# Attention steps of an adaLN block: who issues the six transfers of the row maxima

## The chip, the cores and the metric

One Trainium2 chip, one of its cores. The metric is device time in microseconds (us) for one launch of the whole kernel, the median of several executions.

## The reference

A transformer block with adaptive layer norm on x of 4 batches x 512 tokens x 128 channels: modulation from c, a layer norm, 16-head attention with low-rank projections and a rotary part (head size 8), a residual with a gate, a second layer norm, and an expert-choice mixture of 8 experts. What matters here is the attention:

```python
attn = jnp.einsum('bhqd,bhkd->bhqk', query, key) / scale
attn = jax.nn.softmax(attn, axis=-1)
out = jnp.einsum('bhqk,bhkd->bhqd', attn, value)
```

The scale is sqrt(144) = 12. With 4 batches and 16 heads there are 64 pairs of a batch and a head, each with a 512 x 512 score matrix. The rest (norms, projections, top-k routing, expert matmuls, scatter-add) lies before and after.

## The kernel before, in words

The attention works in NS = 16 steps (numbered 0 to 15 here), each for 4 heads: two at a time on the two halves of the partitions, two one after the other. A score matrix is computed twice. The first time it has queries on partitions, VectorE takes the maximum of each row, negated (`maxima`, line 791). The second time it has keys on partitions, and the negated row maximum is added inside the matmul by three extra contraction rows of the query operand EQ: the maximum is split in three bf16 parts, and EK holds ones in the rows that meet them. ScalarE then only takes exp (line 603).

The maxima of a step travel a chain: VectorE's `mx` is transposed on TensorE (`max_turn`, line 1134), ScalarE copies it to `mxn` (`max_out`, line 573), GpSimd splits it into `mxp`, 16 partitions x 3 parts x 128 (`max_parts`, lines 426 to 433, semaphore s_parts), and **six DMA transfers** of 2 KB put it into rows 48 to 50 and 112 to 114 of EQ (`load_max`, lines 279 to 286). Each gathers 8 partitions of 128 numbers into one row of 1024. The operands themselves are loaded from DRAM by `load_group` (line 277), four transfers of 96 KB each: two for MK and two for MQ (first pass), or two for EK and two for EQ (second pass). Each of the four operands has two slots, for even and odd steps. The semaphore l_e[slot] counts 160 a step: 4 x 16 of the group and 6 x 16 of the maxima; TensorE waits for it ahead of the first second-pass matmul of a step (`exp_unit`, line 1140), and GpSimd before it overwrites mxp (line 423).

**Sync's queue** holds all of this in one order. Its step s waits for the first-pass matmuls of step s+1 (s_mx), issues the MK and MQ loads of step s+3, waits for the second-pass matmuls of step s-1 (s_sc), issues the EK and EQ loads of step s+1, waits for s_parts and issues the six transfers of step s+1. So a step of Sync is 14 issues.

**TensorE's queue** (step, lines 1244 to 1257) runs eight rounds n = 0 to 7 a step: one first-pass unit of step s+2, two second-pass units of step s (`exp_unit`), and half a chunk of the product with the values of step s-1 (`weigh`, line 1162). `max_turn(s + 1)` stands in round 1 and `out_turn` (the transposes of the output, line 1175) in round 4. The second-pass units go through PSUM banks 4, 5 and 7: unit n waits until n-2 exps of the step are done for n > 4, so TensorE is at most three units ahead of ScalarE. The last two steps have other banks, (4, 5) in turn, and step 14 has pieces of the output projection beside it.

**ScalarE's queue** (step, lines 588 to 604) has 16 exps of 128 x 512 a step; ahead of exp 0 stands the copy of the output of step s-2 (`out_copy`, line 580) and ahead of exp 2 the copy `max_out(s + 1)`. It issues no DMA at all.

Of the kernel before, what the change touches and what calls it, by code (L numbers as in the profile page):

```python
# [29 lines left out]
PR = 8 * len(PART_Q)  # L30
# [10 lines left out]
def build(nc, t, out):  # L41
# [11 lines left out]
    with ctx:  # L53
        def sb(name, shape, dt=fp32):
            return ctx.enter_context(nc.sbuf_tensor(name, shape, dt))

        def sem(name):
            return ctx.enter_context(nc.semaphore(name))
# [34 lines left out]
        MQ, EK, MK, EQ = (sb(n, [128, 2, 2, L], bf16) for n in ("MQ", "EK", "MK", "EQ"))  # L93
        mx = sb("mx", [128, 2, 16])
        mxn, mxr = (sb(n, [16, 128]) for n in ("mxn", "mxr"))
        mxp = sb("mxp", [16, 2, 3, 128], bf16)
# [31 lines left out]
        def flat(buf, letters):  # L128
# [67 lines left out]
        l_e = [sem(f"l_e{u}") for u in range(2)]  # L196
        s_mx, s_mxd, s_mt, s_mn, s_pp, s_parts = (
            sem(n) for n in ("s_mx", "s_mxd", "s_mt", "s_mn", "s_pp", "s_parts"))
# [34 lines left out]
        def _(sp):  # L233
# [20 lines left out]
            def store_parts(b, u):  # L254


                for buf, dram, order, done, w in ((kp, ks_dram, PART_K, s_kl, w_k),
                                                  (qp, qs_dram, PART_Q, s_ql, w_q)):
                    sp.wait_ge(done, b + 1)
                    places = dram[b].rearrange("j a d h t -> (a d h) j t")  # L260
                    for p in range(3):
                        at = [j for j in range(len(order)) if order[j] == p]
                        step = at[1] - at[0] if len(at) > 1 else 1
                        sp.dma_start(
                            places[:, at[0]:at[-1] + 1:step, :],
                            buf[:, u, p, :].unsqueeze(1).to_broadcast([128, len(at), L])).then_inc(w[u], 16)

            def load_group(s, kbuf, qbuf, slot, done):

                for buf, part in ((kbuf, ks_dram), (qbuf, qs_dram)):  # L270
                    for half in range(2):
                        if isinstance(s, int):
                            src = part[s // 4:s // 4 + 1, :, half, :, 2 * (s % 4):2 * (s % 4) + 2, :]
                        else:
                            src = part[ds(s // 4, 1), :, half, :, ds((s % 4) * 2, 2), :]
                        rows = slice(64 * half, 64 * half + PR)
                        sp.dma_start(buf[rows, slot], src.rearrange("o j d i t -> (o j) d (i t)")).then_inc(done, 16)  # L277

            def load_max(s, slot):

                sp.wait_ge(s_parts, s + 1)
                for half in range(2):
                    for p in range(3):
                        r = 64 * half + PR + p
                        sp.dma_start(EQ[r:r + 1, slot].rearrange("p i q -> p (i q)"),  # L285
                                     mxp[8 * half:8 * half + 8, slot, p, :]).then_inc(l_e[slot], 16)

            def step(s, u, more_max=True, more=True):
                if more_max:
                    sp.wait_ge(s_mx, 8 * (s + 2))  # L290
                    load_group(s + 3, MK, MQ, 1 - u, l_m[1 - u])
                if more:
                    if not (isinstance(s, int) and s == 0):
                        sp.wait_ge(s_sc, 16 * s)
                    load_group(s + 1, EK, EQ, 1 - u, l_e[1 - u])
                    load_max(s + 1, 1 - u)

            store_parts(0, 0)

# [8 lines left out]
            store_parts(3, 1)  # L308
            sp.wait_ge(s_mx, 8)
            load_group(2, MK, MQ, 0, l_m[0])  # L310
            load_max(0, 0)
            for u in range(2):
                sp.wait_ge(w_k[u], 16 + 96)
                sp.wait_ge(w_q[u], 16 + 96)
            step(0, 0)
            step(1, 1)
            with sp.Fori(1, NS // 2 - 2) as it:
                step(it * 2, 0)
# [203 lines left out]
        def _(act):  # L522
# [45 lines left out]
            def max_out(s):  # L568

                act.wait_ge(s_mt, s + 1)  # L570
                if not (isinstance(s, int) and s == 0):
                    act.wait_ge(s_parts, s)
                nc.scalar.activation(mxn[:], ps[0:16, 7, 0:128], ACT.Copy).then_inc(s_mn, 1)  # L573

            def out_copy(s):

                act.wait_ge(s_pv, s + 1)
                if not (isinstance(s, int) and s == 0):
                    act.wait_ge(s_ot, s)
                nc.scalar.activation(osb[:], ps[:, 6, :], ACT.Copy).then_inc(s_oe, 1)  # L580

            def gates_out(b):

                act.wait_ge(s_gl, b + 1)
                cols = slice(b * TC * NE, (b + 1) * TC * NE)
                nc.scalar.activation(ge[:, cols], ps[:, 1, cols], ACT.Exp, scale=-1.0).then_inc(s_ge, 1)

            def step(s, u, prev=True, more_max=True, last=False, banks=EXP_BANKS):

                for n in range(16):  # L590
                    if n == 0 and prev:
                        out_copy(s - 2)
                    if n == 2 and more_max:
                        max_out(s + 1)
                    if n == 9 and last:
                        out_copy(14)
                    if n in (7, 13) and last:
                        gates_out(n // 8)
                    i, kc, half = n // 8, (n // 2) % 4, n % 2
                    if n == 0 and not (isinstance(s, int) and s < 2):  # L600
                        act.wait_ge(s_pv, s - 1)
                    act.wait_ge(s_sc, 16 * s + n + 1)
                    nc.scalar.activation(PT[:, u, 2 * i + half, kc, :], ps[:, banks[n], :], ACT.Exp,  # L603
                                         scale=SCALE).then_inc(s_ex, 1)

            max_out(0)
            max_out(1)
            step(0, 0, prev=False, more_max=False)
            step(1, 1, prev=False)
            with act.Fori(1, NS // 2 - 1) as it:  # L610
                step(it * 2, 0)
                step(it * 2 + 1, 1)
            step(14, 0, banks=(4, 5) * 8)
            step(15, 1, more_max=False, last=True, banks=(4, 5) * 8)
            out_copy(15)
            gates_out(2)

# [834 lines left out]
```

## Time and profile before

| | us |
|---|---|
| median of 3 executions | 458.95 (457.51 to 459.10) |
| the profiled execution | 458.01 |
| its span in the profile | 456.2 |
| TensorE busy | 329.2 (72%) |
| VectorE busy | 282.7 (62%) |
| ScalarE busy | 200.0 (44%) |
| GpSimd busy | 160.6 (35%) |
| mean granted TensorE clock | 0.827 |

The 1.8 us between the span and the execution's own time lie outside what the profile covers. Busy shares are means over unlike stages: projections until about 77 us, attention until about 275 us, routing until about 340 us, experts to the end.

In the rows further down a time line gives the start in us from the start of the span, the duration in us, engine, line of the kernel, operation, output<-input and the count; brackets give the idle time before and what ended it. "SPq" is Sync's queue of DMA issues, and a row of it is the time that the issue holds the queue, not the transfer. The clock granted to TensorE stands as a share of full speed, 2.4 GHz.

### The profile page before, as it was taken

The page shows a single profiled execution, that of the slowest core. Times are in us where ns is not written, and L with a number is a line of the kernel's source. Part 1 is how long each engine was busy: PE and PEld are TensorE (multiplying, and loading weights), DVE is VectorE, ACT ScalarE, POOL GpSimd, SP SyncE. Part 2 cuts the span into 40 slices and gives each one's busy share as a digit, 9 for nine tenths or more (in the row PEclk, how much of TensorE's full clock was granted, in tenths as well). Part 3 has the DMA queues.
Part 4 walks back from the last instruction along what each step waited for, and adds up shares of the span by engine and source line. Part 5 has one row for each costly group of instructions (what it writes and reads, how often), then busy time and mean ns, then how long its engine had stood idle before and what let it go on. Part 6 is the DMA issues. An engine that isn't in the chain of part 4 may idle for free.

```text
span 456.2 us, 7631 instructions
## 1 busy us (share of the span) xinstructions
PE 329.2 (72%) x2319; PEld 148.8 (33%) x2319; DVE 282.7 (62%) x569; ACT 200.0 (44%) x377; POOL 160.6 (35%) x188
## 2 busy tenths in 40 slices
PE   4898535898899889898899989511155999662740
PEld 3452101223223323133234455310124567431530
DVE  4988988778879869588796741478782234121210
ACT  1523411778778768587797742010030342221110
POOL 2408741041111111111111440300036688888772
PEclk9999855589889989799899986755566899988785
DMA  8204573212222222212211500000513465554331
GB/s 245 58 0 138 192 267 114 79 56 69 64 70 70 70 70 70 64 57 63 73 59 36 164 1 1 23 1 0 166 37 83 115 130 119 105 111 75 47 29 17
DMA packets 37795, 36.60 MB, mean 80 GB/s; under 512 B 5648, under 2 KB 28944, under 8 KB 37776
## 3 DMA queue, kind: packets, MB, share of 16 engines
q1 hardware_dynamic: 31632, 29.94, 21.4%
q0 software_dynamic: 6144, 6.43, 8.6%
q8 instruction: 9, 0.15, 0.1%
q14 instruction: 10, 0.08, 0.1%
HBM read 24.56 MB, written 11.60 MB: 79 GB/s over the span
## 4 chain that ended last, share of the span: by engine, by line
PE 28%; SPq 21%; POOL 17%; DVE 13%; issue 12%; DMA 5%; ACT 2%; DVEq 0%; ACTq 0%; POOLq 0%
SPq L277 13%; POOL out L498 9%; PE ps L1162 8%; SPq L285 8%; POOL ex L487 5%; PE ps L1148 4%; PE ps L1126 4%; DVE mx L791 3%; DVE big L905 3%; PE ps L1336 2%; DMA EQ<-mxp 2%; DMA out<-big,idx 1%; PE ps L1215 1%; PE ps L1368 1%; PE ps L1175 1%
## 5 line engine op out<-in xcount | busy, mean ns | idle before, releaser
L791 DVE TENSOR_REDUCE mx<-ps 128x2 f32<-128x1024 f32 x128 | 149.3, 1218 | 27.9 <-PE ps L1126 27.3
L603 ACT ACTIVATE big<-ps 128x512 f32<-128x512 f32 x256 | 138.9, 596 | 53.0 <-PE ps L1148 50.5
L1162 PE MATMUL ps<-big,VA 128*32 128x256 f32 (+1 forms) x960 | 87.7, 439 | 0.8 <-ACT osb L580 0.8
L1148 PE MATMUL ps<-EQ,EK 51*128 51x512 bf16 x256 | 60.5, 422 | 15.8 <-DMA EQ<-mxp 12.9
L1126 PE MATMUL ps<-MK,MQ 48*128 48x512 bf16 x256 | 57.8, 447 | 16.4 <-DVE mx L791 14.1
L498 POOL DMA_INDIRECT out<-big,idx x32 | 50.3, 1572 | 13.2 <-issue 8.8
L487 POOL DMA_INDIRECT ex<-rows,idx x32 | 34.1, 1066 | 56.4 <-DVE idx L1014 43.2
L649 ACT ACTIVATE big<-ps,b1c 128x512 f32<-128x512 f32 x32 | 22.0, 687 | 63.1 <-PE ps L1336 63.1
L1336 PE MATMUL ps<-big,w1s 128*128 128x512 f32 x64 | 36.3, 689 | 1.2 <-DVE big L977 0.8
L417 POOL COPY VA<-Vall 128x128 f32 (+1 forms) x16 | 4.6, 288 | 92.5 <-PE ps L1162 92.5
L1126 PEld LDWEIGHTS ps<-MK,MQ 48*128 48x128 bf16 x256 | 12.4, 96 | 67.0 <-DVE mx L791 47.1
L1162 PEld LDWEIGHTS ps<-big,VA 128*32 128x32 f32 x960 | 19.6, 111 | 39.2 <-issue 34.8
L1148 PEld LDWEIGHTS ps<-EQ,EK 51*128 51x128 bf16 x256 | 20.7, 96 | 33.9 <-issue 15.1
L1368 PEld LDWEIGHTS ps<-w2s,big 128*128 128x128 f32 x256 | 29.3, 192 | 6.3 <-issue 4.6
L1368 PE MATMUL ps<-w2s,big 128*128 128x128 f32 x256 | 30.2, 276 | 0.9 <-ACT big L649 0.9
L977 DVE COPY big<-ps 128x512 f32<-128x512 f32 x8 | 5.5, 691 | 38.0 <-PE ps L1325 38.0
L426 POOL CAST mxp<-mxn 16x128 bf16<-16x128 f32 x16 | 4.5, 283 | 58.2 <-ACT mxn L573 41.3
L1025 DVE TENSOR_TENSOR big<-ps,b2r 128x256 f32<-128x256 f32 x16 | 6.8, 424 | 28.6 <-PE ps L1368 28.6
L1325 PE MATMUL ps<-ident,ex 128*128 128x128 f32 x32 | 6.4, 335 | 22.4 <-DMA ex<-rows,idx 22.4
L1310 PE MATMUL ps<-big,same_e 128*128 128x3 f16 x15 | 2.8, 187 | 24.5 <-DVE big L905 24.5
L640 ACT ACTIVATE big<-ps 16x64 f32<-16x64 f32 (+1 forms) x2 | 0.5, 266 | 44.1 <-PE ps L1350 44.1
L1336 PEld LDWEIGHTS ps<-big,w1s 128*128 128x128 f32 x64 | 12.7, 224 | 13.9 <-issue 10.0
(162 smaller groups left out, 399.9 us busy)
## 6 DMA issues: line engine op xcount, KB each, us to landing
MK<-k_parts SPq DMA_DIRECT2D x32, 96.0 KB
MQ<-q_parts SPq DMA_DIRECT2D x32, 96.0 KB
EK<-k_parts SPq DMA_DIRECT2D x32, 96.0 KB
EQ<-q_parts SPq DMA_DIRECT2D x32, 96.0 KB
w1s<-in_w SPq DMA_DIRECT2D x8, 256.0 KB, 2.7
w2s<-in_w SPq DMA_DIRECT2D x8, 256.0 KB, 3.1
k_parts<-big SPq DMA_DIRECT2D x4, 384.0 KB, 3.2
q_parts<-big SPq DMA_DIRECT2D x4, 384.0 KB, 3.7
```

The costliest lines, as they stand in the source:

```text
L277: sp.dma_start(buf[rows, slot], src.rearrange("o j d i t -> (o j) d (i t)")).then_inc(done, 16)
L285: sp.dma_start(EQ[r:r + 1, slot].rearrange("p i q -> p (i q)"), mxp[8 * half:8 * half + 8, slot, p, :]).then_inc(l_e[slot], 16)
L487: pool.indirect_dma_start(out=ex[:, e % 2, c, :], out_offset=None, in_=rows_dram, in_offset=bass.IndirectOffsetOnAxis(ap=idx[:, e, c:c + 1 ...
L498: pool.indirect_dma_start(out=out_rows, out_offset=bass.IndirectOffsetOnAxis(ap=idx[:, e, c:c + 1], axis=0), in_=ys[:, e % 2, c, :], in_of ...
L603: nc.scalar.activation(PT[:, u, 2 * i + half, kc, :], ps[:, banks[n], :], ACT.Exp, scale=SCALE).then_inc(s_ex, 1)
L649: nc.scalar.activation(hid[:, u, f, :], ps[:, 1 + f, :], ACT.Gelu, bias=bias).then_inc(s_gelu, 1)
L791: nc.vector.tensor_reduce(mx[:, u, :].rearrange("p (h a) -> p h a", h=2)[:, :, n], ps[:, max_bank(u, n):max_bank(u, n) + 2, :], AX.X, ALU.max,
L1126: ins = mm(ps[:, max_bank(u, n) + half, :], MQ[rows, u, i, qc * 128:(qc + 1) * 128], MK[rows, u, i, :], start=True, stop=True)
L1148: mm(ps[:, banks[n], :], EK[rows, u, i, kc * 128:(kc + 1) * 128], EQ[rows, u, i, :], start=True, stop=True).then_inc(s_sc, 1)
L1162: ins = mm(ps[32 * j:32 * j + 32, 6, cols], VA[:, u, kc, j, :], PT[:, u, j, kc, cols], start=kc == 0 and not cols.start, stop=kc == TC - 1 ...
L1336: mm(ps[:, 1 + f, :], w1s[:, u, f * 128:(f + 1) * 128], exT[:, u, :], start=True, stop=True).then_inc(s_up, 1)
L1368: ins = mm(ps[:, 5 + h, at * 128:(at + 1) * 128], hid[:, u, f, c * 128:(c + 1) * 128], w2s[:, u, f, :], start=f == 0, stop=f == FC - 1)
```

## The change

Sync no longer issues the six transfers. ScalarE does: between max_out(0) and max_out(1) for step 0, and in each step s from 0 to 14, ahead of its exp number 6, for step s+1. The wait for s_parts moves with them. Sources, targets, sizes and the semaphore that they raise stay as they are.

```diff
@@ block.sync
-            def load_max(s, slot):
-
-                sp.wait_ge(s_parts, s + 1)
-                for half in range(2):
-                    for p in range(3):
-                        r = 64 * half + PR + p
-                        sp.dma_start(EQ[r:r + 1, slot].rearrange("p i q -> p (i q)"),
-                                     mxp[8 * half:8 * half + 8, slot, p, :]).then_inc(l_e[slot], 16)
-
@@ step of sync
                     load_group(s + 1, EK, EQ, 1 - u, l_e[1 - u])
-                    load_max(s + 1, 1 - u)
@@
             load_group(2, MK, MQ, 0, l_m[0])
-            load_max(0, 0)
@@ block.scalar
+            def load_max(s, slot):
+
+                act.wait_ge(s_parts, s + 1)
+                for half in range(2):
+                    for p in range(3):
+                        r = 64 * half + PR + p
+                        act.dma_start(EQ[r:r + 1, slot].rearrange("p i q -> p (i q)"),
+                                      mxp[8 * half:8 * half + 8, slot, p, :]).then_inc(l_e[slot], 16)
+
@@ step of scalar
                         gates_out(n // 8)
+                    if n == 6 and not last:
+                        load_max(s + 1, 1 - u)
                     i, kc, half = n // 8, (n // 2) % 4, n % 2
@@
             max_out(0)
+            load_max(0, 0)
             max_out(1)
```

## Rows read from the trace of the kernel before

**Rows 1.** The page, part 4: the chain that ended last, shares of the span.

```profile
PE 28%; SPq 21%; POOL 17%; DVE 13%; issue 12%; DMA 5%; ACT 2%; DVEq 0%; ACTq 0%; POOLq 0%
```

**Rows 2.** Time line of Sync's queue, step 6 and the start of step 7.

```profile
148.97 1.80 SPq L277 DMA_DIRECT2D MK<-k_parts  x2
...
152.91 1.68 SPq L277 DMA_DIRECT2D EK<-k_parts  x2
...
156.29 4.14 SPq L285 DMA_DIRECT2D EQ<-mxp  x6
160.91 1.77 SPq L277 DMA_DIRECT2D MK<-k_parts  x2
```

**Rows 3.** Time line of TensorE, step 6 and the start of step 7.

```profile
149.36 0.39 PE L1148 MATMUL ps<-EQ,EK 51*128 51x512 bf16 x2 [1.44 <-DMA EQ<-mxp]
...
154.88 0.38 PE L1148 MATMUL ps<-EQ,EK 51*128 51x512 bf16 x2
...
159.16 0.39 PE L1126 MATMUL ps<-MK,MQ 48*128 48x512 bf16 x2
161.62 0.40 PE L1148 MATMUL ps<-EQ,EK 51*128 51x512 bf16 x2 [2.08 <-DMA EQ<-mxp]
```

**Rows 4.** Waits of TensorE from 90 to 256 us: total us, times, longest.

```profile
PE ps L1148 <- DMA EQ<-mxp: 12.4, 8, 2.1
```

**Rows 5.** Time line of TensorE: first second-pass unit of steps 0, 1, 2, 14.

```profile
77.19 0.64 PE L1148 MATMUL ps<-EQ,EK 51*128 51x512 bf16 x2
...
87.92 0.61 PE L1148 MATMUL ps<-EQ,EK 51*128 51x512 bf16 x2 [0.55 <-DMA EQ<-mxp]
...
100.09 0.83 PE L1148 MATMUL ps<-EQ,EK 51*128 51x512 bf16 x2
...
245.29 0.39 PE L1148 MATMUL ps<-EQ,EK 51*128 51x512 bf16 x2 [1.08 <-ACT osb L580]
```

**Rows 6.** Tile EQ: issues of the six transfers, ns min/median/max, first and last start.

```profile
L285 SPq DMA_DIRECT2D EQ<-mxp x96: 625/635/713, 71.9 to 252.6; - x96
```

**Rows 7.** The chain that ended last, in order of time: one landing.

```profile
184.03 1.69 DMA EQ<-mxp
```

**Rows 8.** Time line of ScalarE: step 6, and the boundary of steps 9 and 10.

```profile
150.75 0.25 ACT L573 ACTIVATE mxn<-ps 16x128 f32<-16x128 f32 x1
151.10 1.09 ACT L603 ACTIVATE big<-ps 128x512 f32<-128x512 f32 x2
152.45 2.19 ACT L603 ACTIVATE big<-ps 128x512 f32<-128x512 f32 x4 [0.26 <-PE ps L1148]
155.29 4.46 ACT L603 ACTIVATE big<-ps 128x512 f32<-128x512 f32 x8 [0.65 <-PE ps L1148]
159.64 0.60 ACT L580 ACTIVATE osb<-ps 128x512 f32<-128x512 f32 x1
...
198.83 0.60 ACT L580 ACTIVATE osb<-ps 128x512 f32<-128x512 f32 x1
199.31 1.11 ACT L603 ACTIVATE big<-ps 128x512 f32<-128x512 f32 x2
```

**Rows 9.** Time line of GpSimd: last of the four splitting operations, step 6.

```profile
152.47 0.42 POOL L433 TENSOR_TENSOR mxp<-mxr,mxp 16x128 bf16<-16x128 f32 x1
```

**Rows 10.** Windows: us, busy (count) of PE, PEld, DVE, ACT, POOL, PEclk, DMA share, GB/s.

```profile
149.30:161.60 12.30, 10.19 (x101) 3.56 (x101) 10.21 (x11) 9.30 (x18) 1.69 (x5) 1.00 0.21 65
185.80:198.60 12.80, 12.76 (x102) 3.46 (x102) 7.96 (x9) 8.60 (x17) 1.40 (x4) 0.73 0.20 62
```

**Rows 11.** Time line of TensorE: step 9 and the start of step 10.

```profile
185.84 0.61 PE L1148 MATMUL ps<-EQ,EK 51*128 51x512 bf16 x2 [2.07 <-DMA EQ<-mxp]
...
198.58 0.81 PE L1148 MATMUL ps<-EQ,EK 51*128 51x512 bf16 x2
```

**Rows 12.** Time line of ScalarE: the copy of the maxima of step 1.

```profile
76.90 0.27 ACT L573 ACTIVATE mxn<-ps 16x128 f32<-16x128 f32 x1 [10.70 <-PE ps L1134]
```

## The prediction

> **What bounds the kernel now.** I read the chain of waits first. It puts 21% of the span on Sync's queue and 2% on ScalarE [rows 1], which is odd for a queue that computes nothing, so next I read Sync's time line through one attention step. There the reader should see a queue that hardly pauses: its step 6 starts at 148.97, the six transfers of the maxima end at 156.29 + 4.14 = 160.43, and step 7 starts at 160.91 [rows 2]. A step of Sync is 11.5 us of issuing and about half a us of registers and branch.
>
> TensorE's time line shows the other side. The first second-pass unit of step 6 starts at 149.36, that of step 7 at 161.62, after 2.08 us of waiting for the last of the six transfers; its work between them, 149.36 to 159.16 + 0.39 = 159.55, is 10.2 us [rows 3]. Over the attention TensorE waits 12.4 us for these transfers in 8 waits [rows 4]. From the start of step 2 to that of step 14 there are 12 steps in 245.29 - 100.09 = 145.2 us, 12.1 us each [rows 5]. So Sync's issuing is the bound: 12.1, where TensorE at full clock needs 10.2.
>
> **What the change takes away.** Sync loses six issues of 0.64 us [rows 6], with their spacing 4.14 us a step [rows 2]. What is left, from 148.97 to 156.24, is about 7.3 us and is no bound for a step of 10 us or more. The EK and EQ loads, out at 156.2, have more than 5 us until the next step; the six transfers land 1.7 us after the last issue starts [rows 7]. TensorE's wait at the start of a step goes. The removal by itself would be worth 12.1 - 10.2 = 1.9 us a step. GpSimd is not passed by anything: it splits as before and waits for transfers of two steps ago.
>
> **What it adds to ScalarE.** First ScalarE's own work in a step. Eight exps start from 155.29 on, and the copy after them at 159.64, so one takes 0.544 us and 16 take 8.70; the copy of the output holds the engine for 199.31 - 198.83 = 0.48, the copy of the maxima for 151.10 - 150.75 = 0.35 [rows 8]. Sum 9.53 us, so there is 12.1 - 9.5 = 2.6 us of slack in a step. The trace has no DMA issue on ScalarE. The bounds are nothing at all (the issue runs beside the exps) and the price on Sync, 0.69 us with spacing; I take 0.69, since the same instruction with the same shapes is the nearest row, and an instruction of a queue stands ahead of what follows on it. Six are 4.14 us. That is **1.5 us more than the slack**.
>
> A part can hide. ScalarE reaches the issues after exp 5. The split of the maxima ends at 152.47 + 0.42 = 152.89 [rows 9]; back to back, the four exps from 151.10 would end near 153.3, so an issue that waits only for the split can start 0.4 us before the last exp ends. ScalarE's step becomes 9.53 + 4.14 - 0.4 = 13.3 us.
>
> **Who waits for ScalarE.** Behind the issues stand exp 6 and all later ones, and behind exp 6 TensorE: second-pass unit 9 waits for it (three PSUM banks). TensorE comes to units 8 and 9 at 154.88 [rows 3] and would be done with 8 at 155.1. The issues run from 152.9 to 157.0, exp 6 ends at 157.6. So TensorE stands 2.5 us in mid-step, with VectorE's maxima behind it, where it had stood up to 2.1 at the step's start. At full clock its step is 10.2 + 2.5 = 12.7, under ScalarE's 13.3.
>
> **The clock.** A gap can be followed by half clock. The window of step 6, after a gap of 1.44, was granted 1.00; that of step 9, after a gap of 2.07, 0.73, the engine being busy nearly throughout [rows 10, 11]. Step 9 took 198.58 - 185.84 = 12.7 us with no wait inside, against 10.2: a loss of 2.5 us. The bounds of the loss are 0 and 2.5 a step. With a gap of 2.5 us in every step I take the middle, 1.3: TensorE's step is 10.2 + 2.5 + 1.3 = **14.0 us**, and it, not ScalarE, sets the pace. With no loss it is 13.3, with the whole loss 15.2.
>
> **The sum.**
> - Steps 2 to 13: 12 x (14.0 - 12.1) = +22.8 us.
> - Step 0 took 87.92 - 77.19 = 10.7 [rows 5]; it has no product with the values and no output copy. ScalarE needs 8.70 + 0.35 + 4.14 - 0.4 = 12.8 there: +2.1.
> - Step 1 took 12.2 and becomes 14.0: +1.8.
> - Step 14 is full of TensorE work (the projection stands beside it) and has two banks only: the stand of 2.5 is added: +2.5.
> - Step 15 issues nothing: 0. The issues for step 0 stand between two copies, and ahead of the second ScalarE had been idle for 10.7 us [rows 12]: 0. If that cover were gone they would cost up to 4.1.
>
> Together +29.2 on the profiled execution's 458.0 us (span 456.2 and 1.8 around it), 487.2. That execution lies 0.9 under the median of the runs, so the median should come out at 488.
>
> **The lock.** In the rows Sync issues alone [rows 2], and nothing shows two queues issuing together. The Trainium skill, page Perfetto Trace Analysis, section DMA Instruction — HWDGE (DVE, Sync), speaks against the change: a queue's issue waits until the hardware that makes descriptors is its own, since it is shared by the two queues that use it, and the profiled length includes that wait. By that rule the sum would be that of the first rival below; no row here bears on it.
>
> **The rivals.**
> 1. **Slower by far: the two queues hold each other up.** After the change Sync issues its four EK and EQ loads from 152.9 to 156.2 [rows 2], just when ScalarE issues. If each of the four (0.75 us or so) is waited for in full, the mid-step stand grows by 3.0 us in each of 15 steps: +45, some 532; if half of each is exclusive, 510. For: the coincidence in time is certain. Against: no sign of it in a trace with one queue. Chance 0.14.
> 2. **Faster: an issue holds ScalarE for much less than Sync.** With c us an issue ScalarE's step is 9.1 + 6c, and TensorE's 10.2 + (6c - 1.6), plus the clock's loss. Equal to 12.1 is reached at c = 0.49 for the first, and for the second at 0.37 with the middle loss and 0.59 with none; so about 0.5 decides. If an issue costs next to nothing, the step is TensorE's own 10.2, and 12 steps save 12 x 1.9 = 23 us: 436. For: with Sync off the chain no row of a step at full clock needs more than that 10.2. Against: 0.64 us on Sync with hardly any spread between 625 and 713 ns [rows 6]. Chance 0.12. The Trainium skill, page DMA: Bandwidth & Descriptors, section Issuing engines are not separate DMA queues, is on this side: spreading issues over engines saves the issuing queue's time, and nothing else; the rows agree in that Sync's time is what bounds.
> 3. **Even: about 0.5 us an issue.** What Sync gives back ScalarE takes: 459. Chance 0.05.
> 4. **The change does not do what it says**: the transfers come so late in the step that TensorE still waits for them. They would end at 157.0 and land by 159, while the next step starts after 163. If the wait stayed on top, 1 us a step or 503. Chance 0.03.
>
> **The numbers.** Main forecast, 0.66: 488, by itself from 474 (no loss to the clock, and somewhat shorter issues) to 502 (steps of 15). The range reaches down to 466, where an issue of 0.5 to 0.55 us would put it, and up to 516, to take in the half-exclusive lock; outside stay the faster case below and the full lock above. About 0.5% is what a measurement of this kernel can tell from no change. Faster by more than that 0.12, within it 0.05, slower 0.83.
>
> **What would show it.** Right: issues on ScalarE's queue near 0.64 us, six in about 4.1; a gap of ScalarE ahead of exp 6 of some 4 us; TensorE's unit 9 waiting on ScalarE for 2 to 3 us in each step; no wait for the maxima's transfers at a step's start; Sync idle for some 5 us of each step; a period near 14 us; a clock in the attention under the 0.9 to 1.0 of before. Wrong: issues on ScalarE of 0.3 us or less, or exps that run on beside them (faster); issues of 1 us and more while Sync issues, or issues of Sync that lengthen (rival 1); a clock that stays at 1.00, which leaves 13.3 a step and about 479.

## The result, and the profile after

The changed kernel takes 511.88 us (median of 4 executions, 510.63 to 517.37), the kernel before 459.02 beside it (457.51 to 461.36): a ratio of 1.117, 95% interval 1.108 to 1.126. The change makes the kernel 53 us slower. An execution that lies more than 1.5% above the fastest of its kernel is used in no comparison below; that concerns two of the experiments. The forecast was 488 with a range of 466 to 516, so direction and range hold, and the size of the loss was nearly halved: 29 us forecast, 53 measured.

The profiled execution took 510.63 us, its span is 508.8. The chain of waits (page, part 4) no longer passes Sync's queue. It had 21% of the span there [rows 1]; now ScalarE's queue has 11% and ScalarE itself 6%, where both had 2% at most:

```profile
PE 35%; POOL 18%; DVE 13%; issue 13%; ACTq 11%; ACT 6%; DMA 2%; DVEq 0%; POOLq 0%; SPq 0%
PE ps L1163 13%; ACTq L570 10%; POOL out L487 9%; PE ps L1149 7%; PE ps L1127 6%; POOL ex L476 5%; ACT big L603 4%; DVE mx L792 4%; DVE big L906 2%; DMA out<-big,idx 1%; PE ps L1337 1%; ACT osb L578 1%; PE ps L1216 1%; PE ps L1197 1%; POOL big L382 1%
```

The time line of ScalarE, step 6 (line 570 is now the issue, 603 the exp, 562 the copy of the maxima), answers to [rows 8]:

```profile
170.96 0.27 ACT L562 ACTIVATE mxn<-ps 16x128 f32<-16x128 f32 x1
171.42 2.19 ACT L603 ACTIVATE big<-ps 128x512 f32<-128x512 f32 x4 [0.19 <-PE ps L1149]
173.16 4.12 ACTq L570 DMA_DIRECT2D EQ<-mxp  x6
177.40 2.06 ACT L603 ACTIVATE big<-ps 128x512 f32<-128x512 f32 x4 [3.79 <-issue]
180.67 1.09 ACT L603 ACTIVATE big<-ps 128x512 f32<-128x512 f32 x2 [1.20 <-PE ps L1149]
```

The six issues take 4.12 us, as on Sync [rows 2]. They begin 0.45 us before exp 5 ends (171.42 + 2.19 = 173.61), and exp 6 starts at 177.40. Behind the issues there is a second kind of gap: at 180.67 ScalarE waits 1.20 us for TensorE. The time line of TensorE in the same step, which answers to [rows 3]:

```profile
168.97 0.83 PE L1149 MATMUL ps<-EQ,EK 51*128 51x512 bf16 x2
...
174.98 0.38 PE L1149 MATMUL ps<-EQ,EK 51*128 51x512 bf16 x1
178.05 0.61 PE L1149 MATMUL ps<-EQ,EK 51*128 51x512 bf16 x1 [2.70 <-ACT big L603]
178.59 1.08 PE L1163 MATMUL ps<-big,VA 128*32 128x256 f32 x8
...
183.87 0.38 PE L1149 MATMUL ps<-EQ,EK 51*128 51x512 bf16 x2
...
184.75 0.39 PE L1127 MATMUL ps<-MK,MQ 48*128 48x512 bf16 x2
184.98 0.83 PE L1149 MATMUL ps<-EQ,EK 51*128 51x512 bf16 x2
```

TensorE does second-pass unit 8 at 174.98, stands 2.70 us for exp 6, and goes on at half clock: a round's product with the values (line 1163) takes 1.08 us where it takes 0.64 at full clock, and a second-pass pair takes 0.38 again only at 183.87, 5.8 us after the stand ended. The step lasts 184.98 - 168.97 = 16.0 us. Its wait for the transfers at the step's start is gone: in the waits of TensorE there is none on a DMA any more ([rows 4] before), and in its place stands

```profile
PE ps L1149 <- ACT big L603: 32.7, 14, 2.7
```

The windows (columns as in [rows 10]) over steps 2 to 13, first of the kernel before, then of the changed one:

```profile
100.10:245.30 145.20, 130.57 (x1214) 43.18 (x1212) 118.05 (x121) 113.05 (x218) 20.54 (x61) 0.93 0.20 64
```

```profile
104.30:295.60 191.30, 158.46 (x1212) 41.55 (x1210) 120.39 (x121) 111.97 (x218) 20.65 (x61) 0.79 0.15 48
```

The work is the same to the instruction (some records are missing in either), ScalarE's busy time too. TensorE is busy 28 us longer for it, at a clock of 0.79 in place of 0.93: 13.2 us a step, where a step of the kernel before at full clock had 10.2 [rows 10]. Twelve steps take 191.3 us in place of 145.2, which is 15.94 a step in place of 12.10: 46.1 of the 52.6 us between the two spans.

The edge of that stretch, on TensorE's time line, and the first units of steps 0 and 1:

```profile
77.79 0.63 PE L1149 MATMUL ps<-EQ,EK 51*128 51x512 bf16 x2
...
89.91 1.00 PE L1149 MATMUL ps<-EQ,EK 51*128 51x512 bf16 x2
...
104.34 0.83 PE L1149 MATMUL ps<-EQ,EK 51*128 51x512 bf16 x2
...
295.61 0.43 PE L1149 MATMUL ps<-EQ,EK 51*128 51x512 bf16 x2 [0.56 <-ACT big L603]
```

Against [rows 5], step 0 starts 0.6 us later, and step 0 grew by 1.4 us, step 1 by 2.3. From the start of step 14 to the end of the span it is 508.8 - 295.6 = 213.2 us in place of 210.9, so 2.3 more. With 46.1 for the twelve steps these make the 52.6, but for rounding.

### The profile page after: what moved, and what is told of

It is laid out like the page before. It is cut to its first block, busy times and chain, and to the rows that moved or that the text cites. A ratio compares the mean times of both kernels' runs of the same rounds, so it can differ in the third digit from the quotient of the medians.

```text
span 508.8 us, 7631 instructions
## 1 busy us (share of the span) xinstructions
PE 357.4 (70%) x2319; PEld 147.6 (29%) x2319; DVE 285.3 (56%) x569; ACT 199.3 (39%) x377; POOL 161.1 (32%) x188
## 4 chain that ended last, share of the span: by engine, by line
PE 35%; POOL 18%; DVE 13%; issue 13%; ACTq 11%; ACT 6%; DMA 2%; DVEq 0%; POOLq 0%; SPq 0%
PE ps L1163 13%; ACTq L570 10%; POOL out L487 9%; PE ps L1149 7%; PE ps L1127 6%; POOL ex L476 5%; ACT big L603 4%; DVE mx L792 4%; DVE big L906 2%; DMA out<-big,idx 1%; PE ps L1337 1%; ACT osb L578 1%; PE ps L1216 1%; PE ps L1197 1%; POOL big L382 1%
## 5 line engine op out<-in xcount | busy, mean ns | idle before, releaser
L792 DVE TENSOR_REDUCE mx<-ps 128x2 f32<-128x1024 f32 x128 | 151.8, 1221 | 75.7 <-PE ps L1127 75.4
L603 ACT ACTIVATE big<-ps 128x512 f32<-128x512 f32 x256 | 137.6, 599 | 103.1 <-PE ps L1149 52.6
L1149 PE MATMUL ps<-EQ,EK 51*128 51x512 bf16 x256 | 73.5, 466 | 39.3 <-ACT big L603 38.4
L1163 PE MATMUL ps<-big,VA 128*32 128x256 f32 (+1 forms) x960 | 99.1, 492 | 1.7 <-ACT osb L578 1.7
L1127 PE MATMUL ps<-MK,MQ 48*128 48x512 bf16 x256 | 63.8, 490 | 15.3 <-DVE mx L792 13.9
L487 POOL DMA_INDIRECT out<-big,idx x32 | 50.6, 1581 | 13.2 <-issue 9.1
L1163 PEld LDWEIGHTS ps<-big,VA 128*32 128x32 f32 x960 | 21.0, 119 | 54.9 <-issue 41.3
```

The source lines that it names most:

```text
L487: pool.indirect_dma_start(out=out_rows, out_offset=bass.IndirectOffsetOnAxis(ap=idx[:, e, c:c + 1], axis=0), in_=ys[:, e % 2, c, :], in_of ...
L792: nc.vector.tensor_reduce(mx[:, u, :].rearrange("p (h a) -> p h a", h=2)[:, :, n], ps[:, max_bank(u, n):max_bank(u, n) + 2, :], AX.X, ALU.max,
L1127: ins = mm(ps[:, max_bank(u, n) + half, :], MQ[rows, u, i, qc * 128:(qc + 1) * 128], MK[rows, u, i, :], start=True, stop=True)
L1149: mm(ps[:, banks[n], :], EK[rows, u, i, kc * 128:(kc + 1) * 128], EQ[rows, u, i, :], start=True, stop=True).then_inc(s_sc, 1)
L1163: ins = mm(ps[32 * j:32 * j + 32, 6, cols], VA[:, u, kc, j, :], PT[:, u, j, kc, cols], start=kc == 0 and not cols.start, stop=kc == TC - 1 ...
```

## The experiments

All times are medians beside runs of the kernel before on the same chip, which gave 456.23, 456.82 and 455.69 us. The step is read from the transpose of the maxima, which TensorE does once a step (line 1134 before).

**Singles instead of a block.** The changed kernel, with the same six issues on ScalarE, one ahead of each of six exps:

```diff
-                    if n == 6 and not last:
-                        load_max(s + 1, 1 - u)
+                    if 6 <= n < 12 and not last:
+                        load_max(s + 1, 1 - u, range(n - 6, n - 5))
```

> The six issues stay on ScalarE, but one stands ahead of each of the exps 6 to 11 instead of all six ahead of exp 6. Theory (the long stand of TensorE in mid-step costs half clock for some us behind it, 3.1 us of the 15.9 us step): ScalarE's work in a step is the same, 9.5 + 4.1 = 13.7 us, but TensorE stands for under 1 us at a time and keeps its clock, so the step is 13.3 to 14.0 us and the time 478 to 488. Rival (what costs the clock is that TensorE is loaded less over the whole step, 10.2 of 13.7 us, however the gaps lie): the stretches at half clock stay, the step stays over 15 us and the time over 500.

Measured: 445.07 us, 0.972 of the kernel before (0.964 to 0.980), so **faster** than the kernel before. Both theories missed it. ScalarE's time line:

```profile
149.45 0.60 ACT L606 ACTIVATE big<-ps 128x512 f32<-128x512 f32 x1 [0.31 <-PE ps L1152]
149.47 0.64 ACTq L573 DMA_DIRECT2D EQ<-mxp  x1
150.22 0.60 ACT L606 ACTIVATE big<-ps 128x512 f32<-128x512 f32 x1 [0.17 <-issue]
150.24 0.64 ACTq L573 DMA_DIRECT2D EQ<-mxp  x1
```

The issue still takes 0.64 us, but it begins 0.02 us after an exp does and runs beside it. An exp and an issue together take 0.77 us, against 0.54 for an exp alone: a single costs 0.23. So the 4.12 us of the block are not the price of six issues, but that of six issues with nothing between them. The Trainium skill, page Perfetto Trace Analysis, section DVE / Act Engine Instruction (TENSOR_ADD, Activation, etc), has the mechanism: the queue passes an instruction on to the engine and is then free for the next one. These rows agree, with both running from 149.47. The steps take 10.88 to 10.97 us, and the clock in the window 100 to 240 us is 1.00.

**The stand filled with matmuls that do nothing.** Twenty first-pass matmuls, whose results are overwritten later, between units 8 and 9:

```diff
                     exp_unit(s, u, 2 * n, banks)
+                    if n == 4 and more_max:
+                        if not (isinstance(s, int) and s < 2):
+                            pe.wait_ge(s_no, s - 1)
+                        for half in range(2 * 10):
+                            rows = slice(64 * (half % 2), 64 * (half % 2) + PR)
+                            mm(ps[:, max_bank(u, 5) + half % 2, :], MQ[rows, u, 1, 128:256], MK[rows, u, 1, :],
+                               start=True, stop=True)
                     exp_unit(s, u, 2 * n + 1, banks)
```

> The changed kernel with 20 added first-pass matmuls (10 pairs, some 0.22 us each at full clock) between the second-pass units 8 and 9 of steps 0 to 13, in the place where TensorE stands; their results are overwritten, no work is taken away or moved. Theory (clock): the stand is filled, the clock in the attention goes back to about 1.0, TensorE's step is 10.2 + 2.6 = 12.8 and ScalarE's 13.3 sets the pace; 12 steps x (15.9 - 13.4) = 30 us less than the changed kernel, 478 to 485. Rival (the loss is not the clock but the order of the waits around the issues): 512 or more, since work is only added.

Measured: 485.38 us, 1.062 (1.055 to 1.070); with more work than the changed kernel it is 26.5 us faster. TensorE's time line in one step, the added matmuls in line 1259, and the window 100 to 240 us:

```profile
150.31 0.38 PE L1149 MATMUL ps<-EQ,EK 51*128 51x512 bf16 x1
151.15 2.33 PE L1259 MATMUL ps<-MK,MQ 48*128 48x512 bf16 x20 [0.47 <-DVE An L781]
153.32 0.38 PE L1149 MATMUL ps<-EQ,EK 51*128 51x512 bf16 x1
153.63 0.64 PE L1163 MATMUL ps<-big,VA 128*32 128x256 f32 x8
```

```profile
100.00:240.00 140.00, 132.06 (x1258) 45.54 (x1255) 102.56 (x104) 96.82 (x190) 17.15 (x51) 1.00 0.18 58
```

The unit behind the stand takes 0.38 and the product 0.64 us again, the clock is 1.00, and ten of eleven steps, from one transpose of the maxima to the next, take 13.46 to 13.52 us: ScalarE's own pace, forecast at 13.3. This shows both parts of the loss apart. 13.5 - 12.1 = 1.4 us a step is the block on ScalarE, 15.9 - 13.5 = 2.4 us a step is what the half clock behind the stand adds to ScalarE's pace.

**The stand filled with real work.** The product with the values of rounds 4 to 7 done in the stand:

```diff
                     exp_unit(s, u, 2 * n, banks)
+                    if n == 4 and prev:
+                        for m in range(4, 8):
+                            weigh(s - 1, 1 - u, m // 2, slice(m % 2 * (L // 2), (m % 2 + 1) * (L // 2)))
                     exp_unit(s, u, 2 * n + 1, banks)
-                    if prev:
+                    if prev and n < 4:
```

> The changed kernel, but TensorE does the product with the values of rounds 4 to 7 (four half chunks, 2.3 us) between the second-pass units 8 and 9, where it stands, instead of in rounds 4 to 7. Theory: as with the added matmuls the clock stays, and TensorE has less to do behind the stand, so ScalarE's own 13.3 us set the pace: 474 to 482. Rival (what is behind the stand does not matter): 512, within 2 us.

Measured: 486.45 us in one execution, 1.066 of the kernel before; the three others, 496.52 to 500.61, lie over the 1.5%. So it is better than the changed kernel and no better than the added matmuls, and 4 us over the 474 to 482 expected; a single execution gives no interval. The trace is of an execution of 499.81 us. Two neighbouring steps in its windows:

```profile
144.60:158.40 13.80, 12.75 (x101) 3.95 (x101) 9.93 (x11) 8.92 (x19) 1.69 (x5) 0.88 0.18 58
158.40:173.00 14.60, 14.17 (x99) 3.95 (x98) 8.14 (x10) 7.57 (x16) 1.69 (x5) 0.65 0.18 55
```

TensorE idles for only 1.05 and 0.43 us in the whole of these steps, yet the clock is 0.88 and 0.65: in this execution it was low without a stand. The four rounds from which the product was taken now hold only a first-pass pair and a second-pass pair each, while ScalarE takes 1.09 us for two exps, so TensorE works in short bursts there. That these thin rounds are the cause is a guess that no run tested, and why the execution of 486.45 us was 13 us shorter stays open, as it has no trace.

**Two on ScalarE, four on Sync.** The block ahead of exp 6 has two issues, Sync keeps the others:

```diff
+            def load_max(s, slot, which=range(2, 6)):
...
-                        load_max(s + 1, 1 - u)
+                        load_max(s + 1, 1 - u, range(2))
```

> Two of the six issues on ScalarE ahead of exp 6, four stay with Sync. Theory (each queue is paid 0.69 us an issue, and TensorE stands only by what its three-unit lead does not cover): Sync's step is 12.1 - 1.4 = 10.7 us, ScalarE's 9.5 + 1.4 - 0.4 = 10.5, TensorE's 10.2; the step is 10.7 to 11.2 and the time 442 to 450, faster than both kernels. Rival (any block of ScalarE in mid-step gives TensorE a gap and half clock): a step of 12 us or more, 459 or more.

Measured: 442.25 us, 0.967 (0.960 to 0.974), and 10.71 us a step: the theory's number, Sync's 12.1 - 1.4. That Sync is what sets it is not shown. Its queue hardly waits (4.7 us in all from 100 to 225 us), but TensorE's matmuls wait there only once for one of the six transfers, 0.4 us, and for ScalarE's exps and output copies 3.1 us in all; ScalarE's step had been worked out at 10.5.

**No transfers at all** from step 2 on. This kernel leaves out the loading of the maxima for steps 2 to 15 and uses those of steps 0 and 1; the waits count 64 in place of 160 for those steps.

```diff
                     load_group(s + 1, EK, EQ, 1 - u, l_e[1 - u])
-                    load_max(s + 1, 1 - u)
+                    if isinstance(s, int) and s == 0:
+                        load_max(s + 1, 1 - u)
```

> The kernel before, without the six transfers from step 2 on (those of steps 0 and 1 stay, so later steps use old maxima): the price of all of them, on whichever queue. Theory: Sync's step is 12.1 - 4.1 = 8 us and nobody else issues, so TensorE's 10.2 us and its waits for ScalarE at the step's boundary set the pace, 10.3 to 10.7 us: 436 to 442. Rival (with Sync off, VectorE's maxima or ScalarE come to the same 11 us as in the kernel with two issues moved): no faster than that kernel, 442 or more.

Measured: 437.39 us, 0.959 (0.954 to 0.963), a step of 10.47 us. This is the floor for any place of the issues in this kernel: 19 us under the kernel before. TensorE sets it; it is busy for 122.1 of the 125 us from 100 to 225.

**Three singles on ScalarE, three on Sync.**

```diff
-                    if n == 6 and not last:
-                        load_max(s + 1, 1 - u)
+                    if n == 6 and not last:
+                        load_max(s + 1, 1 - u, range(0, 1))
+                    if n == 8 and not last:
+                        load_max(s + 1, 1 - u, range(1, 2))
+                    if n == 10 and not last:
+                        load_max(s + 1, 1 - u, range(2, 3))
```

> Three of the six issues on ScalarE, one each ahead of the exps 6, 8 and 10, three with Sync. Theory (an issue alone between exps runs beside the exp ahead of it and costs ScalarE 0.77 - 0.54 = 0.23 us, as the spread kernel's rows show): ScalarE's step is 9.5 + 0.7 = 10.2, Sync's 12.1 - 2.1 = 10.0, TensorE's 10.2; the step is 10.3 to 10.6, the time 436 to 440, some 3 us under the kernel with two moved. Rival (the fewer issues on ScalarE the better): 443 or more.

Measured: 438.59 us over 6 executions, 0.962 (0.956 to 0.967). Two steps' transposes of the maxima on TensorE's time line, 10.46 us apart:

```profile
146.18 0.28 PE L1155 MATMUL ps<-ident,mx 128*16 128x128 f32 x1
...
156.64 0.28 PE L1155 MATMUL ps<-ident,mx 128*16 128x128 f32 x1
```

That is the floor's step. Nine of the eleven steps between these transposes keep it, with all six transfers hidden. The other two, early in the loop, take 11.42 and 12.18 us; there TensorE waits once for a transfer, and from 124.5 to 136.3 us it was granted 0.86:

```profile
122.62 0.39 PE L1169 MATMUL ps<-EQ,EK 51*128 51x512 bf16 x2 [1.21 <-DMA EQ<-mxp]
```

This version beats both kernels.

**Three in a block on ScalarE, three on Sync**: as the last one, but `load_max(s + 1, 1 - u, range(3))` ahead of exp 6.

> Three issues on ScalarE in one block ahead of exp 6, three with Sync, against the kernel with the same three as singles (438.6 us, 10.46 a step). Theory: the block costs 0.69 x 3 - 0.45 = 1.6 us in place of 0.7, so ScalarE's step is 11.1 and TensorE stands 0.5 us; 11.1 to 11.3 a step, 445 to 449, with the clock at 1.0. Rival (ScalarE's slack swallows a block of three): 438 to 441.

Measured: 447.95 us, 0.982 (0.975 to 0.989). TensorE's time line, its stands and the same transposes:

```profile
113.86 0.28 PE L1151 MATMUL ps<-ident,mx 128*16 128x128 f32 x1
119.09 0.39 PE L1165 MATMUL ps<-EQ,EK 51*128 51x512 bf16 x1 [0.44 <-ACT big L619]
...
125.13 0.28 PE L1151 MATMUL ps<-ident,mx 128*16 128x128 f32 x1
```

A step is 11.27 us here and the stand 0.44, both as worked out; every other step is 11.36 with a stand of 0.53. The same three issues cost 0.8 us a step more as a block than as singles.

**Four in a block, two on Sync**: `range(4)` ahead of exp 6.

> Four of the six in one block ahead of exp 6, two with Sync: a point between two and six. Theory (a block of k costs ScalarE 0.69 k - 0.4 and makes TensorE stand 0.69 k - 1.6): ScalarE's step is 9.5 + 2.8 - 0.4 = 11.9, the stand 1.2 us, so TensorE's is 11.4 with its clock and up to 13 where the clock falls; 11.9 to 12.8 and 456 to 468. Rival (the stand costs only from the point where it reaches the 2.6 us of six issues, and an issue runs beside exps otherwise): 11 us and 445.

Measured: 464.98 and 469.97 us, 1.018 and 1.029 of the kernel before; the two others, 472.48 and 474.36, lie over the 1.5%. So it is slower than the kernel before, at the upper end of the expected 456 to 468. From the profile of the execution of 464.98 us:

```profile
115.38 0.28 PE L1151 MATMUL ps<-ident,mx 128*16 128x128 f32 x1
121.36 0.39 PE L1165 MATMUL ps<-EQ,EK 51*128 51x512 bf16 x1 [1.19 <-ACT big L619]
...
127.40 0.28 PE L1151 MATMUL ps<-ident,mx 128*16 128x128 f32 x1
```

The step is 12.02 and the stand 1.19, against 11.9 and 1.2 worked out, with the clock kept. But four of the eleven steps last 13.5 to 13.6 us, though their stands are as long as the others' (1.18 to 1.27). Two windows, the first around a stand of 1.27, the second around one of 1.18:

```profile
151.00:163.10 12.10, 10.57 (x105) 3.54 (x109) 9.79 (x11) 9.23 (x19) 1.70 (x5) 1.00 0.21 66
163.10:176.60 13.50, 12.06 (x105) 3.52 (x109) 9.95 (x11) 9.23 (x19) 1.70 (x5) 0.87 0.19 59
```

So behind a stand of 1.2 us the clock fell in some steps and stayed in others, while behind the 2.3 to 2.7 of the changed kernel it fell in all.

**Three pairs on ScalarE**, ahead of the exps 6, 8 and 10; Sync has none:

```diff
+                    if n in (6, 8, 10) and not last:
+                        load_max(s + 1, 1 - u, range(n - 6, n - 4))
```

> All six on ScalarE in three pairs, ahead of the exps 6, 8 and 10. Theory (a run of k issues without an exp between them costs ScalarE 0.69 k - 0.45 us, since only the first runs beside an exp: 0.24 for one, 3.7 for six): three pairs cost 3 x 0.93 = 2.8 us, ScalarE's step is 12.3; TensorE's lead of three units covers each pair, so the clock stays; 12.2 to 12.6 a step, 458 to 466. Rival (what counts is only that the stand stays under a us, not how many issues run beside an exp): 11.0 a step as with singles, 445.

Measured: 451.72 us, 0.988 (0.981 to 0.995): between the two theories, and a miss of both. ScalarE's time line:

```profile
153.38 0.60 ACT L606 ACTIVATE big<-ps 128x512 f32<-128x512 f32 x1 [0.97 <-PE ps L1152]
153.49 0.64 ACTq L573 DMA_DIRECT2D EQ<-mxp  x1
153.87 0.59 ACT L606 ACTIVATE big<-ps 128x512 f32<-128x512 f32 x1
154.16 0.63 ACTq L573 DMA_DIRECT2D EQ<-mxp  x1
154.90 0.60 ACT L606 ACTIVATE big<-ps 128x512 f32<-128x512 f32 x1 [0.43 <-PE ps L1152]
```

The issue that stands behind exp 7 in the queue begins at 153.49, before exp 7 starts at 153.87: the queue is more than an exp ahead of the engine. So up to two exps can cover a run of issues, and the second and third pair cost 1.52 - 1.09 = 0.43 us each, not 0.93. Only the first pair is paid in full: the split ends at 151.91 and its issues begin at 151.94, beside exp 5 and with 0.46 us of it left. The step is 11.5 us.

**All six on GpSimd**, behind the split, counted by a semaphore of their own (l_g), with a wait for the second-pass matmuls two steps back:

```diff
+                if not (isinstance(s, int) and s < 2):
+                    pool.wait_ge(s_sc, 16 * (s - 1))
...
+                        pool.dma_start(EQ[r:r + 1, u].rearrange("p i q -> p (i q)"),
+                                       mxp[8 * half:8 * half + 8, u, p, :]).then_inc(l_g[u], 16)
...
-                    pe.wait_ge(l_e[u], (s // 2 + 1) * 160)
+                    pe.wait_ge(l_e[u], (s // 2 + 1) * 64)
+                    pe.wait_ge(l_g[u], (s // 2 + 1) * 96)
```

> All six on GpSimd, right behind the split, with a semaphore of their own; Sync and ScalarE issue none. GpSimd's rows for its indirect issues are 1.07 and 1.57 us each. Theory: the last issue stands 152.9 + 6 x 1.07 = 159.3 at the earliest against a step that starts 11 us after 149.4, and it lands 2 to 3 us later, so TensorE waits at each step's start for 1 to 2 us or more: a step of 12 to 13 us, 458 to 472. Rival (GpSimd's issues of plain transfers are much shorter than its indirect ones, or land sooner): 10.3 to 10.7 a step, 436 to 442.

Measured: 440.68 us, 0.963 (0.957 to 0.969). The rival was right. GpSimd's time line:

```profile
157.79 3.10 POOL L432 DMA_DIRECT2D EQ<-mxp  x6 [0.68 <-PE ps L1148]
```

Six issues take 3.10 us, 0.52 each, half of the 1.07 that the estimate was made from. They end at 160.9 against a step that starts at 163.7 on TensorE, which never waits for them. The step is 10.47, the floor's. Between this kernel, the one with three singles and the floor the measurements decide nothing: their intervals overlap.

## Why the prediction was right in direction and short in size

- **What bound the kernel** (Sync at 12.1 us a step, TensorE at 10.2): right. Without the transfers the step is 10.47 and the time 19 us less.
- **Price of an issue on ScalarE** (0.69 us with spacing, the block 4.1 us): right; 4.12.
- **What hides of it** (0.4 us, set by the split): right; 0.45. ScalarE's pace of 13.3 us was measured as 13.5, where the clock was kept by added matmuls.
- **TensorE's stand** (2.5 us behind unit 8): right; 2.3 to 2.7 in each of steps 2 to 13. With blocks of four and three the same rule gave 1.2 and 0.5, and 1.19 and 0.44 were measured.
- **The loss to the clock** (0 to 2.5 us a step, 1.3 taken): **this is the term that failed**. TensorE's step is 15.94 = 10.2 of work + 2.5 of stand (the mean of the twelve) + 3.2, so the loss is over the upper bound, and well over the middle that was taken. Its busy time says nearly the same: 13.2 us a step in place of 10.2, so 3.0. The bound came from one step of the kernel before with a gap of 2.07 at its start. There the gaps were shorter and the clock kept at 1.00 in seven of the twelve steps, and I took this as a guide for stands of 2.5 us, which cost the clock in every step: the twelve were granted 0.70 to 0.89, and the shortest lasts 14.9 us, where 13.5 is the pace with the clock kept. 12 x (3.2 - 1.3) = 23 of the 24 us by which the forecast was short. That the result still fell in the range, 4 us from its upper end, owes something to luck: the range reached to 516 for the sake of a lock between the queues, which is not what made the time.
- **Steps 0, 1 and 14** (+2.1, +1.8, +2.5): +1.4, +2.3, +2.3.
- **The lock** (0.14): the rule cited from the Trainium skill, page Perfetto Trace Analysis, section DMA Instruction — HWDGE (DVE, Sync), can be seen in one issue, and hardly in the steps. The one is the first of ScalarE's 96, for step 0. It starts at 68.71, while Sync's queue is in its stores of line 264, and takes 1.215 us: 0.62 until these end at 69.33, and the 0.63 of an issue alone.

```profile
66.77 2.56 SPq L264 DMA_DIRECT2D q_parts<-big  x3
L570 ACTq DMA_DIRECT2D EQ<-mxp x6: 627/684/1215, 68.7 to 72.7; - x6
```

  ScalarE has nothing else to do there, so it costs nothing. In the steps, the six take 4.12 us beside Sync's issues, and in a step in which Sync had finished its own by 282.7 they take

```profile
284.56 3.92 ACTq L570 DMA_DIRECT2D EQ<-mxp  x6
```

  So the lock costs 0.2 us of 4.1 in a step at most, not the 3.0 of the rival. Perhaps it costs less: one step earlier they take 3.93 with Sync's EQ loads from 268.16 to 269.61 beside them. Sync's issues beside them keep their length too: 1.68 us for the two EK loads at 172.28, the same as in [rows 2]. The time came into the rival's neighbourhood of 510 for another reason.
- **Faster, if an issue held ScalarE for under 0.5 us** (0.12): the case exists, though not in the change as made. As singles the same six issues hold ScalarE for 0.23 us each and the kernel gains 2.8%; as pairs they hold it for (11.48 - 9.53) / 6 = 0.33 and it gains 1.2%; as a block for (4.12 - 0.45) / 6 = 0.61, and it loses 12%. The threshold of 0.5 lies between, but no run stands near it. The forecast had rejected this rival by the issue's length, which does not decide; what stands beside the issue does.

## What to carry to other kernels

In this kernel an issue on ScalarE costs its length only where nothing is already under way on the engine: put single issues between the engine's long instructions and each costs a fraction (0.23 of 0.64 us here), put them in a block and nearly the whole is paid, along with the stand of every engine behind it. When the stand is TensorE's, price the half clock that follows it too, and take at least the worst that the trace shows, not the middle, once it comes in every pass of a loop; here even that worst, 2.5 us, was under the 3.2 measured. Before moving work off a saturated queue, find the least that brings that queue under the next bound: three of six, as singles, gave all there was to gain, as did all six on GpSimd, which had the time.

## What the runs showed that I had not expected

- Added matmuls that do nothing made the changed kernel 26.5 us faster, by keeping TensorE's clock at 1.00 in place of 0.79.
- Work moved into the stand did not surely do the same: in the traced execution the clock was 0.65 to 0.88 with hardly any idle time on TensorE. Why is not shown.
- Stands of the same 1.2 us were followed by a clock of 1.00 in some steps and of 0.87 in others.
- ScalarE's queue runs more than one exp ahead of the engine: an issue that stands behind exp 7 began 0.38 us before exp 7 did.
- An issue of a plain transfer of 2 KB takes 0.52 us on GpSimd, 0.64 on Sync and on ScalarE.
